# Own key/value projections of the last attention: from plain fp32 products to products of high and low parts

## What was changed

The 16 own chunks of `l3` (piece `p`, chunk `k`, i = 4p + k) get high parts in free memory (`kv_hi`) and low parts written over the raw weights (`kv_lo`). ScalarE makes all high parts, VectorE the low parts 5, 7, 9, 11, 13, 14 and 15, GpSimd the other nine. TensorE runs 12 fp32r products for each own product in place of 4 fp32 ones. High parts 0 to 5 are cut before the feed-forward block's tokens are copied out, 6 and 7 inside that block, 8 to 15 at the head of attention `l3`. The plain copy of the tokens (`hT`) is no longer made for `l3`. Some cuts of query and output weights move in the order of their engines.

```diff
+OWN3 = [(KV_JOBS.index((L3, p, 1)), k) for p in range(4) for k in range(KD)]
+LOW_DVE = (5, 7, 9, 11, 13, 14, 15)
...
+            def own_split(j):            # TensorE
+                l, p, own = KV_JOBS[j]
+                out = kv_bank(j)[:, :]
+                pe.wait_ge(sem("hT_hi"), AT_INDEX[l.name])
...
+                for k in range(KD):
+                    i = OWN3.index((j, k))
+                    pe.wait_ge(sem(kv_lo_made(i)[0]), kv_lo_made(i)[1])
+                    raw, hi, lo = kv_parts(i)
+                    pe.matmul(out, hTh[:, k, :], hi, start=k == 0, stop=False)
+                    pe.matmul(out, hTh[:, k, :], lo, start=False, stop=False)
+                pe.wait_ge(sem("hT_lo"), AT_INDEX[l.name])
+                for k in range(KD):
+                    last = pe.matmul(out, hTl[:, k, :], kv_parts(OWN3.index((j, k)))[1], start=False, stop=k == KD - 1)
+                last.then_inc(sem("kv_mm"), 1)
...
+            def kv_cut(chunks_):         # ScalarE
+                for i in chunks_:
...
+                    copy(hi, raw).then_inc(sem("kv_hi"), 1)
...
-                norm_out(AT[l.name], whole=l.own_keys, parts=True)
+                norm_out(AT[l.name], whole=l is L1, parts=True)
                 first()
+                if l is L3:
+                    kv_cut(range(8, 10))
+                    kv_out(jobs[0])
                 cut_until(start + 1, KD - 1)
-                if jobs:
+                if l is L1:
                     kv_out(jobs[0])
                 squares(n0)
-                cut_until(start + 2, 1 if jobs else KD - 1)
+                if l is L3:
+                    kv_cut(range(10, 12))
+                else:
+                    cut_until(start + 2, 1 if jobs else KD - 1)
                 if jobs:
                     kv_out(jobs[1])
+                if l is L3:
+                    kv_cut(range(12, 14))
                 qT_out(n0)
                 squares(n0 + 1)
+                if l is L3:
+                    kv_cut(range(14, 16))
+                    cut_until(start + 2, 1)
+                    kv_out(jobs[2])
                 cut_until(start + 2, KD - 1)
-                for j in jobs[2:3]:
-                    kv_out(j)
+                if l is L3:
+                    exps(n0)
                 cut_until(o_piece(n0), 1)
-                exps(n0)
+                if l is not L3:
+                    exps(n0)
                 for j in jobs[3:]:
                     kv_out(j)
...
-            experts(2, F2, lambda: kv_out(c3 + 3), nothing, ...)
+            kv_cut(range(0, 6))
+            experts(2, F2, lambda: kv_out(c3 + 3), lambda: kv_cut(range(6, 8)), ...)
...
+            kv_low(0)                    # GpSimd, ahead of attention l3
             norm_rstd(FF[2])
+            kv_low(1)
             add_bias(2, bias2)
+            kv_low(2)
             key_norms(c3 + 3)
             pool.wait_ge(sem("gated"), 3)
+            for i in (3, 4, 6):
+                kv_low(i)
             cut_until(q_piece(L3.n0), KD - 1)
             attention(L3, nothing, nothing)
...
+                if l is L3:              # VectorE, attention l3
+                    cut_until(start + 1, 1)
+                    for i in (5, 7, 9):
+                        kv_low(i)
+                    keys_hat(jobs[0])
...
+                        kv_low(11)
                     keys_hat(jobs[1])
+                    if l is L3:
+                        kv_low(13)
...
+                if l is L3:
+                    kv_low(14)
+                    kv_low(15)
```

More of the change, by code:

```diff
@@ L201, in groups_before, with kv_lo_made @@
     return L1.end if j < job_of(L3, 3, 0) else L2.end
+OWN3 = [(KV_JOBS.index((L3, p, 1)), k) for p in range(4) for k in range(KD)]
+LOW_DVE = (5, 7, 9, 11, 13, 14, 15)
+def kv_lo_made(i):
+    dve = i in LOW_DVE
+    return "kv_lo_dve" if dve else "kv_lo_pool", len([c for c in range(i + 1) if (c in LOW_DVE) == dve])
 def last_job_of_piece(m):
@@ L234, in build @@
         kv_ring = [None] * KV_RING
+        kv_at = o
         for s in range(KV_RING):
@@ L240, in build @@
         for l in (L1, L2):
+            l2_at = o
             kT[l.name], o = at("kT_" + l.name, [P, l.groups, 2 * l.keys], F32, o)
@@ L245, in build @@
         for s in range(2):
+            spare_at = (o, o + P * HG * 4, o + 2 * P * HG * 4)
             q_hat[s], o = at(f"q_hat{s}", [P, HG, P], F32, o)
@@ L315, in build @@
         assert o2 <= l1_at + 4 * L1.groups * (2 * L1.keys + NB * L1.d)
+        low4_at = o
         low4, o = at("low4", [P, KD, 256], I32, o)
@@ L318, in build @@
         wT3, o = at("f3_w", [P, KD, D], F32, o)
+        f2_at = o
         fw[2], o = at("f2_w", [P, KD, F2.cols], F32, o)
@@ L355, in build @@
         recT, rec_rows = dT[0], K0
+        kv_hi, kv_lo = [None] * len(OWN3), [None] * KV_RING
+        for s in range(KV_RING):
+            kv_lo[s], _ = at(f"kv_lo{s}", [P, KD, 4 * P], F32R, kv_at + s * KD * 4 * P * 4)
+        for first, offset in ((0, l2_at), (8, f2_at), (12, l2_at)):
+            for k in range(KD):
+                kv_hi[first + k], offset = at(f"kv_hi{first + k}", [P, D], F32R, offset)
+        for i, offset in zip(range(4, 8), (low4_at, *spare_at)):
+            kv_hi[i], _ = at(f"kv_hi{i}", [P, D], F32R, offset)
         ps = {}
@@ L407, in build, with kv_parts @@
         AT_INDEX = {"l1": 1, "l2": 2, "l3": 3}
-        WHOLE = {1: 1, 2: 2, 3: 3, 5: 4, 6: 5, 7: 6}
+        WHOLE = {1: 1, 2: 2, 3: 3, 5: 4, 7: 5}
         CENTRED = (1, 2, 3, 4, 6)
         RSTD_OF = {phase: i + 1 for i, phase in enumerate((0, 1, 2, 3, 5, 6, 7))}
+        def kv_parts(i):
+            j, k = OWN3[i]
+            place = KV_PLACE[piece_of(L3, KV_JOBS[j][1])]
+            return kv_ring[place][:, k, :], kv_hi[i][:, :], kv_lo[place][:, k, :]
         def used(i):
@@ L542, in outputs_taken @@
                     pe.wait_ge(sem("oT_full"), n - L2.n0)
+            def own_split(j):
+                l, p, own = KV_JOBS[j]
+                out = kv_bank(j)[:, :]
+                pe.wait_ge(sem("hT_hi"), AT_INDEX[l.name])
+                pe.wait_ge(sem("khat"), j - 1)
+                outputs_taken(groups_before(j))
+                if j in LATE:
+                    pe.wait_ge(sem("x_done"), AT[LATE[j].name])
+                for k in range(KD):
[5 more added lines that the diff above has]
+                pe.wait_ge(sem("hT_lo"), AT_INDEX[l.name])
+                for k in range(KD):
+                    last = pe.matmul(out, hTl[:, k, :], kv_parts(OWN3.index((j, k)))[1], start=False, stop=k == KD - 1)
+                last.then_inc(sem("kv_mm"), 1)
             def kv_step(j, k):
@@ L568, in kv_product @@
             def kv_product(j, steps=range(KD)):
+                l, p, own = KV_JOBS[j]
+                if own and l is L3:
+                    own_split(j)
+                    return
                 for k in steps:
@@ L1023, in cut_until @@
                     done[0] += 1
+            def kv_cut(chunks_):
+                for i in chunks_:
+                    raw, hi, lo = kv_parts(i)
+                    place = KV_PLACE[piece_of(L3, i // KD)]
+                    act.wait_ge(sem(f"kv_in{place}"), 16 * came(piece_of(L3, i // KD)))
+                    if i == 8:
+                        act.wait_ge(sem("ff_mm"), 3)
+                    if i >= 12:
+                        act.wait_ge(sem("kv_mm"), OWN3[i - 12][0] + 1)
+                    copy(hi, raw).then_inc(sem("kv_hi"), 1)
             def kv_out(j):
@@ L1263, in _ @@
             attention(L2, lambda: kv_out(c3 + 1), lambda: kv_out(c3 + 2))
-            experts(2, F2, lambda: kv_out(c3 + 3), nothing, lambda: (cut_until(q_piece(L3.n0 + 1), 1), dequantised_out(range(2))))
+            kv_cut(range(0, 6))
+            experts(2, F2, lambda: kv_out(c3 + 3), lambda: kv_cut(range(6, 8)), lambda: (cut_until(q_piece(L3.n0 + 1), 1), dequantised_out(range(2))))
             attention(L3, lambda: dequantised_out(range(2, KD)), nothing)
@@ L1297, in norm_rstd, with kv_low @@
                 power(rstd[:, :], ve[:, :], 1).then_inc(sem("ln_rstd"), 1)
+            def kv_low(i):
+                raw, hi, lo = kv_parts(i)
+                pool.wait_ge(sem("kv_hi"), i + 1)
+                pool.tensor_tensor(lo, raw, hi.bitcast(F32), ALU.subtract).then_inc(sem("kv_lo_pool"), 1)
             def key_norms(j):
@@ L1353, in attention @@
                 first()
+                if l is L3:
+                    cut_until(start + 1, 0)
+                    kv_low(8)
+                    key_norms(jobs[0])
                 cut_until(start + 1, KD - 1)
-                if jobs:
+                if l is L1:
                     key_norms(jobs[0])
                 query_norms(n0)
+                if l is L3:
+                    kv_low(10)
                 if jobs:
                     key_norms(jobs[1])
-                cut_until(start + 2, 0 if jobs else KD - 1)
+                if l is L3:
+                    kv_low(12)
+                else:
```

(12 more changed lines are left out.)

## What the kernel has to compute

```python
def _L3_xattn_ref(latents, context, Wq, Wk, Wv, Wo, q_norm_w, k_norm_w):
    # 32 query heads, 8 key/value heads of 128, eps 1e-6; rms_norm over each head
    kv = jnp.concatenate([context, latents], axis=1)
    q = rms_norm(heads(latents @ Wq), q_norm_w)
    k = rms_norm(heads(kv @ Wk), k_norm_w)
    v = heads(kv @ Wv)
    probs = softmax(q k^T / sqrt(128))
    return (probs @ v) @ Wo
x = x + _L3_xattn_ref(_layernorm(x), ctx_4096, L3_xattn_Wq, ...)
```

## The kernel as it stood

| | |
|---|---|
| median of 3 runs | 302.51 us (301.68 to 302.6) |
| the profiled execution, its time | 302.55 us |
| its span, slowest core (all cores) | 300.7 us (298.0 to 300.7) |
| granted TensorE clock | 0.999 to 1.0 on all cores |
| TensorE matmul busy | 286.2 us, 95% |
| VectorE busy | 198.9 us, 66% |
| ScalarE busy | 178.5 us, 59% |
| GpSimd busy | 136.5 us, 45% |
| share of TensorE in the chain that ended last | 75% |
| share of VectorE, ScalarE, GpSimd in that chain | 11%, 4%, 3% |

### Its profile

How to read it: one execution, slowest core, us unless ns; L and a number is a source line. 1 busy time by engine, 2 the same in 40 slices (tenths; PEclk the granted TensorE clock), 3 DMA queues, 4 the chain that set the end, 5 groups by cost and what they waited for, 6 DMA issues and landing times.

```text
span 300.7 us, 4328 instructions; the slowest of 8 cores (298.0 to 300.7 us)
## 1 busy us (share of the span) xinstructions
PE 286.2 (95%) x1323; PEld 190.8 (63%) x1323; DVE 198.9 (66%) x403; ACT 178.5 (59%) x578; POOL 136.5 (45%) x119
## 2 busy tenths in 40 slices
PE   7799999999999999999999999999999999999895
PEld 4258964576766537666677665556657777777654
DVE  2689846434886666689989777785246877763532
ACT  1237135317878456588777555236687989895631
POOL 1427612413544606766676424314363777660212
PEclk9999999999999999999999999999999999999999
DMA  6999604489499593637778675400330866770001
GB/s 157 289 317 330 229 0 139 177 257 293 180 295 293 199 286 122 211 94 228 255 266 279 226 251 211 153 0 3 139 139 0 276 215 227 265 251 29 1 2 35
DMA packets 10230, 55.02 MB, mean 183 GB/s; under 512 B 1056, under 2 KB 2848, under 8 KB 4960
## 3 DMA queue, kind: packets, MB, share of 16 engines
q1 hardware_dynamic: 9920, 54.46, 54.6%
q10 hardware_dynamic: 288, 0.29, 0.4%
HBM read 54.48 MB, written 0.26 MB: 182 GB/s over the span
## 4 chain that ended last, share of the span: by engine, by line
PE 75%; DVE 11%; ACT 4%; issue 4%; POOL 3%; DMA 2%; SPq 0%; POOLq 0%; DVEq 0%; ACTq 0%
PE ps_y L886 7%; PE ps_oT L563 6%; PE ps_s L831 6%; PE ps_oT L863 4%; PE ps_pT L563 4%; PE ps_y L563 3%; PE ps_qb L783 3%; PE ps_qb L785 3%; PE ps_qb L784 3%; PE ps_qT L816 2%; PE ps_y L906 2%; PE ps_y L894 2%; PE ps_y L895 2%; PE ps_qa L783 2%; PE ps_pT L845 2%
## 5 line engine op out<-in xcount | busy, mean ns | idle before, releaser
L1290 POOL TENSOR_TENSOR w_lo<-w_raw,w_hi 128x512 fp32r<-128x512 f32 (+1 forms) x64 | 87.8, 1387 | 54.7 <-ACT w_hi L1003 35.4
L1003 ACT ACTIVATE w_hi<-w_raw 128x512 fp32r<-128x512 f32 (+1 forms) x124 | 69.7, 621 | 5.2 <-PE ps_y L906 5.0
L1413 DVE TENSOR_TENSOR w_lo<-w_raw,w_hi 128x512 fp32r<-128x512 f32 (+1 forms) x60 | 57.9, 979 | 5.8 <-ACT w_hi L1003 5.5
L1280 POOL TENSOR_TENSOR q_rnorm<-q_meansq,minus_half 128x4 f32<-128x4 f32 x16 | 20.6, 1286 | 32.5 <-DVE q_meansq L1453 32.4
L886 PE MATMUL ps_y<-w_raw,oT_full 128*128 128x512 f32 x64 | 30.1, 593 | 0.0
L894 PE MATMUL ps_y<-w_hi,oT_hi 128*128 128x512 f32 x44 | 23.9, 544 | 0.0
L831 PEld LDWEIGHTS ps_s<-kT_l,qT 128*128 128x128 f32 (+1 forms) x160 | 19.7, 191 | 5.9 <-issue 5.0
L831 PE MATMUL ps_s<-kT_l,qT 128*128 128x128 f32 (+2 forms) x160 | 21.6, 278 | 0.6
L1280 POOL TENSOR_TENSOR k_rnorm<-k_meansq,minus_half 128x2 f32<-128x2 f32 x12 | 8.4, 700 | 30.0 <-DVE k_meansq L1453 29.9
L1180 ACT ACTIVATE scores<-ps_s,minus_max 128x128 f32<-128x128 f32 x48 | 17.1, 378 | 4.8 <-DVE minus_max L1696 4.8
L886 PEld LDWEIGHTS ps_y<-w_raw,oT_full 128*128 128x128 f32 x64 | 11.9, 189 | 9.7 <-issue 8.7
(11 more groups left out here) (276 smaller groups left out, 643.7 us busy)
## 6 DMA issues: line engine op xcount, KB each, us to landing
w_raw<-in_l_q SPq DMA_DIRECT2D x16, 1024.0 KB, 5.6
w_raw<-in_l_o SPq DMA_DIRECT2D x16, 1024.0 KB, 5.6
kv_ring<-in_l_kv SPq DMA_DIRECT2D x8, 1024.0 KB, 8.6
w_raw<-in_l_q SPq DMA_DIRECT2D x4, 768.0 KB, 17.7
w_raw<-in_l_o SPq DMA_DIRECT2D x4, 768.0 KB, 7.3
kv_ring<-in_l_kv SPq DMA_DIRECT2D x2, 768.0 KB, 10.3
f_w<-in_f_ar SPq DMA_DIRECT2D x1, 1296.0 KB, 8.8
small<-in_small SPq DMA_DIRECT2D x1, 594.0 KB, 17.1
```

The source lines that it names most:

```text
L1003: return act.activation(out, in_, ACT.Copy)
L1280: return pool.tensor_tensor(out, in_, mhalf[:, 0:n], ALU.pow)
L1290: pool.tensor_tensor(lo, raw, hi.bitcast(F32), ALU.subtract).then_inc(sem("w_lo_pool"), 1)
L1413: return dve.tensor_tensor(out, in0, in1, ALU.subtract)
```

## Forecast, written ahead of the run

TensorE was taken to bound the kernel where the change acts. From 302.5 us, 0.9 us left of the products' saving came off and 1.4 us for blocked VectorE operations was added: 303.0 us, range 300.6 to 304.5 us.

## Measured

Slower: a run takes 1.1% more time than it did.

| | before | changed |
|---|---|---|
| median | 302.16 us (301.68 to 302.6, 4 runs) | 305.4 us (305.25 to 305.6, 4 runs) |
| ratio, 95% interval | | 1.0111 [1.0085, 1.0137], slower |
| span in the profile, median of the eight cores | 299.25 us | 301.80 us |

The account below looks back on a forecast made before the run.

Parts of the forecast that it names:

- What the products save: On TensorE at attention l3: four own products as twelve fp32r products each save 4 x 0.65 = 2.6 us, all on the path.
- What ScalarE's cuts and order eat at the head: Head of attention l3: transposed probabilities leave ScalarE about 1.0 us earlier, not 2.6, so about 0.9 us of saving remains.
- That GpSimd and VectorE shut one another out: They exclude one another with both inputs in SBUF; a VectorE low part took 1.52 us against 0.68 us alone.
- What that costs in the block: GpSimd's three low parts behind the gates block VectorE's dequantisation or low part, delaying l3's tokens; taken as 1.4 us.
- two discrete cases: VectorE behind the gates: one blocked operation costs about 0.9 us, two about 2.1 us.
- its slower case: Both VectorE operations blocked, gates a little too: start slips 2.3 us against 0.9 won, 303.9 us; slower by over 0.3%: 0.37.

## Looking back

### Why the prediction was wrong

It forecast 303.0 us, no measurable change (range to 304.5 us); the kernel took 305.4 us. The main cause of the slowdown is the collision of GpSimd's new low parts with VectorE's operations on SBUF in the feed-forward block: it delays attention `l3` by 2.59 us, and nothing of that delay is left when no low part is made (10.52 us for the block, as before, against 13.11 us). "Block" is the stretch from the norm ahead of the feed-forward block to the norm of attention `l3`; "head" is that from the first own product to the first product of probabilities and values. What the faster products should have paid back was used up at the head, by ScalarE's eight cuts there and by the new order of steps.

- **What the products save** (forecast 4 x 0.65 = 2.6 us, all on the path): right. With TensorE's products alone changed, the head took 21.90 us in place of 24.70 us (2.80 us less) and the kernel 0.86% less.
- **What ScalarE's cuts and order eat at the head** (forecast 1.6 us, leaving 1.0 us, rounded down to 0.9 us): this step failed in size. Cuts and order cost 2.44 us, measured with no low parts: 1.51 us by the new order (of ScalarE's steps and the few moved on VectorE and GpSimd, not priced apart), 0.93 us by the eight cuts. The two output cuts moved behind the first exponentials cost 0.90 us; with them put back, the wait for the transposed probabilities fell from 1.12 to 0.25 us. These two cuts the prediction had. Of late copies it named only that of the last own product. The third is late too: in the changed kernel ScalarE began its squares 15.71 us into the head, against 14.87 us with the products alone, and VectorE had a blocked low part of a query weight (1.43 us) and a copy of keys to do ahead of the mean that waits for them. The row maxima, and the exponentials with them, queue behind these keys. Low parts at the head took the last 0.36 us, and the net gain was nil.
- **That GpSimd and VectorE shut one another out** (forecast from one low part that took 1.52 us in place of 0.68 us): right, and the place was right. The Trainium skill's page "SBUF — State Buffer", section "Who interferes with whom", has a `tensor_tensor` with both inputs in SBUF contend with GpSimd's reads, and its section "SBUF: two separate sides" calls the shared port pair an exclusive lock. By that rule each of the two operations waits until the GpSimd operation in progress ends, and the trace agrees: 2.18 and 1.76 us in place of 1.22 and 0.68 us, 0.96 and 1.08 us more, where a GpSimd low part that nothing blocks took 1.25 us. Operations with an input in PSUM kept their length.
- **What that costs in the block** (forecast 1.4 us, between 0.9 us for one blocked operation and 2.1 us for two): this term failed most, against 2.59 us measured. Both operations were blocked, one after another. Three GpSimd subtractions alone, added behind the gates of the kernel before, lengthened the block by 1.89 us (2.1 us in the forecast for two blocked operations), and the three low parts held back in the changed kernel gave 1.89 us back. The prediction took a value between two discrete cases where the order of the queues decides: GpSimd had its next operation waiting each time that VectorE finished one, so the engines took turns.
- **A term put at nothing**: the low parts ahead of the gates, the small VectorE operations that release TensorE's next work. The low part behind GpSimd's addition of the bias blocked the first dequantisation step (2.23 us in place of 1.23 us), and the gates came 0.70 us later; this 0.70 us is what the block kept with the three low parts held back (11.22 us). The prediction had the gates only in its slower case.

Put together: +2.59 us for the block, -0.10 us for the start (the plain copy of the tokens is gone) and 0.00 us for the head, where +1.4 and -0.9 us were forecast. That is 2.5 us of the 3.2 us (2.6 to 4.1 us) that the times show. The median core took 2.6 us longer over all executions; the rest is that the slowest core stood further above it, for which no cause is shown.

### What to carry to other kernels

Before work goes to an engine because it is idle, look at what the other engine of a shared path does in just that stretch: for VectorE and GpSimd list the operations with all inputs in SBUF, and count most of a foreign operation (here 0.96 and 1.08 us of 1.25 us) for each of them as long as the other queue is not empty. In a fixed program order a cut costs nothing only in a gap that stays a gap after the change; the same two cuts cost 0.90 us more behind the exponentials than ahead of them, where ScalarE had to wait anyway (1.41 us of idle time, of which the cuts left 0.36 us). And a part of a change can be priced by itself with operands that are already there: the products alone showed that the saving existed, and so that it was lost elsewhere.

### What the runs showed of the hardware

GpSimd and VectorE took turns when both had operations on SBUF queued. With two VectorE operations between them (1.22 and 0.68 us alone, 2.18 and 1.76 us here) three GpSimd subtractions took 5.16 us, in the changed kernel and with unread subtractions alike. Under VectorE's operations with an input in PSUM three such subtractions took 3.75 us. A small operation can take long too: ahead of the gates a VectorE operation on 128x32 elements took 1.22 us in the changed kernel and 1.15 us before, both times while GpSimd added the bias on 128x512 elements. No run has it alone, so its wait is likely but not shown.

```profile
193.65 1.22 DVE L1939 SCALAR_TENSOR_TENSOR zeros_centred<-w_sum,small 128x32 f32<-128x32 f32 x1
```
